# One order table for units, fills and single-engine work in a fused attention and ternary-FFN kernel

## The edit

One table `ORDER` gives, for each of the 16 steps, the order of the score units (0, 1, 2), the bank fills, and the work of single engines (names with a star); each engine runs its part of it. Before, units came first, then fills, then the rest. Banks are now set for each fill by hand. The FFN weights' passes move into iteration -1 and from GpSimd to VectorE, with a fused form. `relu_T` grows from 4 to 8 chunks, so that the wait of an FFN fill is for the image before. Two small layer-norm operations move from GpSimd to VectorE, the constants are zeroed by VectorE, only where they are read, and some GpSimd operations change their order.

```diff
-GENERAL = {
-    0: [("xt0", "next"), ("pv3", "prev"), ("y2", "late")],
-    1: [("xt1", "next"), ("otok3", "prev")],
...
-    7: [("x2t0", "prev"), ("v01", "next"), ("x2t1", "prev")],
-    8: [("ffn0", "prev"), ("ffn1", "prev")],
-    9: [("pv1", "own"), ("ffn2", "prev"), ("mt3", "own")],
-    10: [("otok1", "own"), ("ffn3", "prev"), ("v2", "next")],
-    11: [("ffn4", "prev"), ("ffn5", "prev")],
-    12: [("ffn6", "prev"), ("ffn7", "prev")],
...
-WEIGHTS = {0: ["low_bv"], 1: ["low01"], 2: ["low23"], 3: ["low45"], 4: ["low67"],
-           6: ["w1t0"], 7: ["w1t1"], 8: ["w1t2"], 9: ["w1t3"], 11: ["scale2"],
-           14: ["w2t0", "w2t1"], 15: ["w2t2", "w2t3"]}
-SQUARE_STEPS = {10: 0, 11: 2, 12: 4, 13: 6}
+ORDER = {
+    0: [0, "*wo", "pv3", "xt0", 1, "xt1", 2, "mt1"],
+    1: [0, 1, "otok3", "y2", 2, "low_bv"],
+    2: [0, 1, "ont1", "qk0", 2],
+    3: [0, 1, "proj0", "*scales1", "*tern0", "qk1", "*split", 2],
+    4: [0, "low01", 1, "proj1", "*high0", 2, "*tern1", "pv0"],
+    5: [0, "mt2", "*norm2", 1, "*middle0", 2, "qk2", "*normalize2"],
+    6: [0, "qk3", "otok0", 1, 2],
+    7: [0, "x2t0", "v01", "low23", 1, 2, "*split", "*high1", "x2t1"],
+    8: [0, "*edges", 1, 2, "pv1", "ffn0", "mt3"],
+    9: [0, "w1t0", 1, "*tern2", "ffn1", "low45", "ffn2", "otok1", 2, "*tern3", "low67"],
+    10: [0, 1, "*middle1", "ffn3", "*square0", 2, "*square2"],
+    11: [0, 1, "v2", "*scales2", "ffn4", "w1t1", "ffn5", "*split", "*round2", 2],
+    12: [0, "scale2", 1, "*square4", "ffn6", 2, "ffn7"],
+    13: [0, 1, "*square6", "*round6", 2, "*norm1", "*proj0", "*proj1", "mt0", "pv2", "w1t2"],
+    14: [0, 1, "w1t3", 2, "ont0", "w2t0", "w2t1", "y0", "w2t2"],
+    15: [0, 1, 2, "y1", "*normalize1", "w2t3", "*split", "otok2"],
 }
-BANK_OF = {name: i % BANKS for names in (EVERY, ONCE) for i, name in enumerate(names)}
+BANK_OF = {name: k for k, names in enumerate((
+    "xt0 otok3 mt1 ont1 qk1 proj1 mt2 qk3 x2t0 ffn1 pv1 mt3 otok1 ffn3 v2 ffn5 ffn7 pv2 otok2 y0 low_bv w1t2 scale2 w2t0 w2t2".split(),
+    "pv3 y2 xt1 qk0 proj0 qk2 pv0 otok0 v01 x2t1 ffn0 ffn2 ffn4 ffn6 ont0 mt0 y1 low01 low23 low45 low67 w1t0 w1t1 w1t3 w2t1 w2t3".split(),
+)) for name in names}
...
-            ("load", it < B - 2), ("weights", it == 0))
+            ("load", it < B - 2), ("weights", it == -1))
...
-        relu_T = sb("relu_T", [P, 4, S])
+        relu_T = sb("relu_T", [P, NM, S])
...
-            pool.memset(imgA[:, :, :], 0.0)
-            pool.memset(imgB[:, :, :], 0.0)
-            pool.memset(h_new[:, :, :], 0.0).then_inc(consts_ready, 1)
...
-                wait_alone(pool, moments_done[k], n + 1)
-                pool.tensor_scalar(var_eps[:, k, :], moments[:, k, :, 1], EPS, None, ALU.add)
-                pool.tensor_scalar(neg_mean[:, k, :], moments[:, k, :, 0], -1.0, None, ALU.mult).then_inc(eps_added[k], 1)
...
             def body(it):
                 nxt = it + 1
...
-                if has("weights", it):
-                    ternary_fc((4, 5, 6, 7))
+                if has("load", it):
+                    differences(it + 2)
                 if has("next", it):
                     rest(nxt, 0)
...
-                if has("weights", it):
-                    ternary_proj()
...
-                if isinstance(it, int) and it == -1:
-                    pool.wait_ge(half1_ready, 1)
-                    ternary_fc((0, 1, 2, 3))
                 if has("load", it):
                     make_rstd(0, it + 2)
...
                 if kind == "ffn" and n % 2 == 0:
-                    if not (isinstance(it, int) and it == 1 and n < 4):
-                        wait_alone(act, squares_ready, (it - 1) * 4 + n // 2 - 1)
-                    take(name, it, relu_T[:, n % 4, :], func=ACT.Relu)
+                    if not (isinstance(it, int) and it == 1):
+                        wait_alone(act, squares_ready, (it - 1) * 4)
+                    take(name, it, relu_T[:, n, :], func=ACT.Relu)
...
+                dve.memset(imgA[:, :, IMG:IMG + 1], 0.0)
+                dve.memset(imgB[:, :, IMG:IMG + 1], 0.0)
+                dve.memset(imgB[96:P, 1, 0:IMG], 0.0)
+                dve.memset(h_new[64:P, 2, :], 0.0).then_inc(pads_ready, 1)
...
+            def ternary(w, half, out, i, below):
+                step(dve.tensor_scalar(below, w[:, i, :], half[:, 1, i:i + 1], None, ALU.is_lt))
+                step(dve.scalar_tensor_tensor(out=w[:, i, :], in0=w[:, i, :], scalar=half[:, 0, i:i + 1], in1=below,
+                                              op0=ALU.is_gt, op1=ALU.subtract))
...
             def layer_norm(k, src, n):
...
+                wait_alone(dve, moments_done[k], n + 1)
+                dve.tensor_scalar(var_eps[:, k, :], moments[:, k, :, 1], EPS, None, ALU.add)
+                dve.tensor_scalar(neg_mean[:, k, :], moments[:, k, :, 0], -1.0, None, ALU.mult).then_inc(eps_added[k], 1)
...
             def body(it):
                 for s in range(STEPS):
-                    for unit in UNITS[s % 2]:
-                        scores(it, s // 2, s % 2, *unit)
-                    for name, part in GENERAL[s]:
-                        if has(part, it):
+                    for name in ORDER[s]:
+                        if name in (0, 1, 2):
+                            scores(it, s // 2, s % 2, *UNITS[s % 2][name])
+                        elif name in BANK_OF and has(part_of(name), it):
                             general(name, it)
```

More of the change, by code:

```diff
@@ L66 @@
-WEIGHTS = {0: ["low_bv"], 1: ["low01"], 2: ["low23"], 3: ["low45"], 4: ["low67"],
-           6: ["w1t0"], 7: ["w1t1"], 8: ["w1t2"], 9: ["w1t3"], 11: ["scale2"],
-           14: ["w2t0", "w2t1"], 15: ["w2t2", "w2t3"]}
-SQUARE_STEPS = {10: 0, 11: 2, 12: 4, 13: 6}
-USES = [use for s in range(STEPS) for use in GENERAL[s] + [(name, "weights") for name in WEIGHTS.get(s, ())]]
+ORDER = {
[16 rows of a table added]
+}
+PART_OF = dict(xt="next", mt="own", qk="next", v="next", pv="own", otok="own", ont="own", proj="prev", x2t="prev",
+               ffn="prev", y="prev")
@@ L72, with part_of, kind_of @@
+PART_OF.update(low_bv="weights", low="weights", w1t="weights", scale="weights", w2t="weights")
+def part_of(name):
+    return PART_OF[name] if name in PART_OF else PART_OF[name.rstrip("0123456789")]
+def kind_of(name):
+    return (name[:-1], int(name[-1])) if name[-1].isdigit() else (name, 0)
+USES = [use for s in range(STEPS) for use in [(name, part_of(name)) for name in ORDER[s] if name in BANK_OF]]
 BANKS = 2
-EVERY = [name for name, part in USES if part != "weights"]
-ONCE = [name for name, part in USES if part == "weights"]
@@ L490, in low_squares @@
                     wait_alone(pool, square_high, (it - 1) * 2 + m // 4 + 1)
-                pool.tensor_tensor(act_T[1][:, m:m + 2, :], relu_T[:, m % 4:m % 4 + 2, :],
+                pool.tensor_tensor(act_T[1][:, m:m + 2, :], relu_T[:, m:m + 2, :],
                                    act_T[0][:, m:m + 2, :].bitcast(F32), ALU.subtract).then_inc(squares_ready, 1)
@@ L525, in low_part @@
                                    ALU.subtract).then_inc(low_part_ready, 1)
[L527 to L558, removed]
             def body(it):
@@ L588, in body @@
                     low_part(nxt, 1)
-                if has("weights", it):
-                    ternary_proj()
                 if has("prev", it):
-                    for m in (0, 2, 4, 6):
-                        low_squares(it, m)
-                if isinstance(it, int) and it == -1:
-                    pool.wait_ge(half1_ready, 1)
-                    ternary_fc((0, 1, 2, 3))
+                    low_squares(it, 0)
+                    low_squares(it, 2)
+                    low_squares(it, 4)
+                    low_squares(it, 6)
                 if has("load", it):
@@ L665, in take_general @@
                     take_maxima(name, it, n)
+                if kind == "w1t":
+                    take_wait(act, name, it)
+                    act.activation(w1T[0][:, n // 2, 4 * P * (n % 2):4 * P * (n % 2 + 1)], bank[BANK_OF[name]][:, :],
+                                   ACT.Copy).then_inc(w1T_high, 1)
+                if kind == "w2t":
+                    take(name, it, w2T[:, 2 * n:2 * n + 2, :].rearrange("p m d -> p (m d)"))
                 if kind == "xt":
@@ L683, in square @@
                 step_taken(act, f"ffn{m + 1}", it)
-                two_chunks = relu_T[:, m % 4:m % 4 + 2, :]
+                two_chunks = relu_T[:, m:m + 2, :]
                 if m % 4 == 0:
@@ L711, in body @@
[L711 to L722, removed]
-                    take_wait(act, f"w1t{n}", 0)
-                    act.activation(w1T[0][:, n // 2, m * P:(m + 4) * P], bank[BANK_OF[f"w1t{n}"]][:, :],
-                                   ACT.Copy).then_inc(w1T_high, 1)
-                if s in (14, 15):
-                    for n in (2 * (s - 14), 2 * (s - 14) + 1):
-                        take(f"w2t{n}", 0, w2T[:, 2 * n:2 * n + 2, :].rearrange("p m d -> p (m d)"))
+                    for name in ORDER[s]:
```

(154 more changed lines are left out.)

112 lines of the change are left out of this document (24 added, 88 removed).

## The program it belongs to

```python
h = clip(|x - x_right_down| + |x_down - x_right|, 0, 1)      # 2x2 edge kernels, 256 rows
h = concatenate([h, txt], axis=1)                            # (32, 333, 256)
h = h + attn(layernorm(h))        # softmax(q k^T / 4 - slope_h * |i - j|) v, then W_out, biases
h = h + ffn(layernorm(h))

def bitlinear(x, w):
    scale = clip(mean(|w|, axis=1), 1e-5, None)
    tern = clip(round(w / scale), -1, 1)
    return x @ (tern * scale).T
def ffn(x):
    r = maximum(bitlinear(x, w_fc) + gate * (x @ v.T @ fast_b.T @ u.T), 0)
    return bitlinear(r * r, w_proj)
```

## Where the time went without the edit

| | |
|---|---|
| time, median of 3 | 1974.67 us |
| profiled execution, its own time | 1974.18 us |
| its span, mean granted clock | 1972.4 us, 0.981 |
| TensorE (PE) busy | 1764.0 us, 89% |
| weight loads (PEld) busy | 1386.2 us, 70% |
| VectorE (DVE) busy | 1251.6 us, 63% |
| ScalarE (ACT) busy | 1132.8 us, 57% |
| GpSimd (POOL) busy | 864.8 us, 44% |
| busiest lines in the chain of waits | PE bank L1107 26%, PE slot L1058 10% |

### One profiled run, no edit

The page is one execution under the profiler, slowest core; times in us unless marked ns, Lnnn a source line. Parts: engine busy times, 40 slices in busy tenths (PEclk is TensorE's granted clock), DMA queues, the critical chain, the costliest instruction groups (busy, mean ns, idle before and its releaser), DMA issues.

```text
span 1972.4 us, 51589 instructions
## 1 busy us (share of the span) xinstructions
PE 1764.0 (89%) x15606; PEld 1386.2 (70%) x15606; DVE 1251.6 (63%) x2688; ACT 1132.8 (57%) x2665; POOL 864.8 (44%) x768
## 2 busy tenths in 40 slices
PE   3679999999999999999999999999999999999985
PEld 2457777777777777777777777777777777777764
DVE  4467666666676666666666666666666666666641
ACT  1256665556665565666566666655566655666551
POOL 5754444344444433444434344443444544334312
PEclk9599999999999999999999999999999999999998
DMA  4122222221222222122222212222212222221210
GB/s 115 54 63 63 77 81 79 77 69 56 71 78 77 83 68 75 49 77 83 75 81 68 70 58 75 81 79 77 69 57 70 78 77 83 69 74 49 71 37 14
DMA packets 169074, 138.44 MB, mean 70 GB/s; under 512 B 29673, under 2 KB 160283, under 8 KB 169019
## 3 DMA queue, kind: packets, MB, share of 16 engines
q1 hardware_dynamic: 169040, 138.00, 21.8%
HBM read 22.73 MB, written 10.91 MB: 17 GB/s over the span
## 4 chain that ended last, share of the span: by engine, by line
PE 48%; DVE 17%; issue 14%; ACT 10%; POOL 10%; DVEq 1%; ACTq 0%; POOLq 0%; DMA 0%; SPq 0%
PE bank L1107 26%; PE slot L1058 10%; PE bank L1079 6%; DVE row_max L819 5%; ACT probsT L656 4%; PE slot L1060 3%; POOL act_T_low L491 3%; DVE stats L824 2%; DVE x2T_low L813 2%; PE bank L1099 2%; ACT x L692 2%; POOL var_eps L477 2%; POOL rstd L480 2%; ACT o_normT_high L624 1%; ACT relu_T L687 1%
## 5 line engine op out<-in xcount | busy, mean ns | idle before, releaser
L819 DVE TENSOR_REDUCE row_max<-slot 128x2 f32<-128x666 f32 (+1 forms) x768 | 630.5, 844 | 247.5 <-PE slot L1060 247.4
L656 ACT ACTIVATE probsT<-slot 128x333 f32<-128x333 f32 (+1 forms) x1536 | 580.0, 444 | 304.1 <-PE slot L1060 301.2
L1060 PEld LDWEIGHTS slot<-diagonal,ident_bf 128*128 128x128 bf16 (+1 forms) x3072 | 324.0, 105 | 124.5
L1060 PE MATMUL slot<-diagonal,ident_bf 128*128 128x128 bf16 (+1 forms) x3072 | 406.5, 213 | 0.0
L1058 PE MATMUL slot<-k_aug,q_aug 105*128 105x333 bf16 (+1 forms) x1536 | 353.6, 312 | 49.7 <-ACT probsT L656 37.6
L1058 PE MATMUL slot<-q_aug,k_aug 108*128 108x333 bf16 (+1 forms) x1536 | 350.8, 310 | 4.0 <-DVE row_max L819 4.0
L491 POOL TENSOR_TENSOR act_T_low<-relu_T,act_T_high 128x666 fp32r<-128x666 f32 x128 | 206.1, 1611 | 281.4 <-DVE act_T_high L949 188.3
L1079 PE MATMUL bank<-probsT,v_sb 128*32 128x333 f32 (+1 forms) x3072 | 242.2, 447 | 1.5 <-DVE w1T_low L789 1.1
L1107 PE MATMUL bank<-w2T,act_T_high 128*128 128x256 f32 (+1 forms) x768 | 196.6, 294 | 19.0 <-POOL act_T_low L491 18.4
L517 POOL TENSOR_TENSOR qk<-qk,qk_parts 128x666 f32<-128x666 f32 x64 | 93.5, 1461 | 267.6 <-DVE qk_parts L912 260.7
L565 POOL TENSOR_TENSOR x<-x,h_mid 128x768 f32<-128x768 f32 x32 | 58.1, 1815 | 307.6 <-DVE x L876 307.6
(11 more groups left out here) (127 smaller groups left out, 3324.9 us busy)
## 6 DMA issues: line engine op xcount, KB each, us to landing
q_aug<-qk_parts SPq DMA_DIRECT2D x768, 41.6 KB, 2.2
k_aug<-qk_parts SPq DMA_DIRECT2D x768, 41.6 KB, 2.2
v_sb<-v_next SPq DMA_DIRECT2D x32, 768.0 KB, 4.1
h_old<-h_bias SPq DMA_DIRECT2D x32, 384.0 KB, 2.7
imgA<-x_dram SPq DMA_DIRECT2D x32, 256.0 KB, 3.9
out_dram<-x SPq DMA_DIRECT2D x32, 256.0 KB
imgB<-x_dram SPq DMA_DIRECT2D x32, 128.0 KB, 3.6
imgB<-x_dram SPq DMA_DIRECT2D x32, 112.0 KB, 2.8
```

The lines of the kernel that those rows point to most:

```text
L656: last = act.activation(probsT[0:rows(t), h % RING, t, :], slot[k][0:rows(t), i, 0:S], ACT.Exp, scale=slope(h))
L819: dve.tensor_reduce(row_max[0:rows(t), (p // 2) % 2, t, 2 * (p % 2):2 * (p % 2) + 2], slot[k][0:rows(t), :, 0:S], AX.X, ALU.max).then_inc( ...
L1060: last = pe.matmul(slot[k][0:rows(t), i, here], ident_bf[0:rows(t), 0:rows(t)], diagonal[0:rows(t), int(what == "exp"), 0:rows(t)], start= ...
```

## A guess before measuring

TensorE was taken to bound the kernel from 120 to 1860 us, the first 120 us being bound otherwise. 1974.7 us less 22 for start-up and 29 for the steady part, drain 0, gave 1924 us, range 1892 to 1960 us.

## Timing with the edit

Faster: a run takes 6.3% less time than it did.

The changed kernel takes 1850.60 us (median of 4 runs, 1846.21 to 1852.34), beside 1974.82 us for the kernel before in the same comparison (4 runs). The ratio is 0.9366, 95% interval 0.9348 to 0.9384. The profiled execution took 1851.63 us with a span of 1849.8 us and a mean granted clock of 0.985. Per launch the change saves 124 us; the forecast was 51.

A forecast was written before the change was run, and what follows sets the result against it.

The forecast's parts named there:

- the right sign: Whole launch: faster by over 0.2%, chance 0.89; within 0.2% 0.04, slower 0.07.
- the steady term: 120 to 1860 us: a quarter of TensorE's idle time goes, 1 us in each of 29 stretches, 29 us.
- new collisions: Steady part: new clashes of bank choices, given as why the gain isn't more than 1 us a stretch.
- The drain: End of the launch: perhaps 0 to 3 us gained, counted as 0.
- Start-up: First 120 us: weight passes leave GpSimd, fewer constants, small operations on VectorE; 22 us gained.
- The first transposes: Start-up: fewer constants before the first image load, and var_eps and neg_mean on VectorE, give about 4 us.
- Iteration -1: Start-up: VectorE takes on roughly 20 us of weight work, so this becomes shorter by perhaps 3 us.
- Iteration 0: Start-up: this loses the weight work and its waits, about 15 us gained.
- The larger relu_T: Steady part: eight chunks let FFN fills run without waiting for this image's low squares; no size of its own.
- The rival: Whole launch: later-emptied slots cost 1 us a stretch, start-up gives only 10 us; about 1994 us; chance of slower 0.07.
- The rival's other half: Start-up: VectorE's work in iteration -1 is fully exposed, so start-up gives only 10 us; chance of slower 0.07.

The follow-up runs named there:

- the mixed order: The changed kernel's own order, fills between the units; kept with banks in turns instead of hand-set banks, it took 1910.55 us, 0.9655 of the kernel before.

## Review

### Why the prediction was wrong

The prediction had the right sign and named the right place: in the steady part TensorE bounds the kernel, and nine tenths of what was won there is its idle time. That only idle time could go missed 9.1 us of busy time. The launch took 1850.6 us, below the range of 1892 to 1960 us. The main cause of the measured outcome is that the order table, its banks and the GpSimd order that goes with it remove most of TensorE's waits for slots and banks: 4.11 us idle per image became 1.17, and 58.00 us per image became 54.73. With the old order, bank turns and GpSimd order, and all the rest of the change kept, the kernel took 1953.04 us and 57.71 us per image; 102.4 us of the gain are the table's, with its banks and its GpSimd order. Of those 2.98 us per image the new order gives 1.25 us (with banks in turns the kernel took 1910.55 us, 56.46 us per image) and the hand-set banks 1.73 us, of which 1.5 us is a single wait.

**The step that failed: the size of the steady term.** The prediction said that a quarter of the idle time would go, 1 us in each of 29 stretches, 29 us in all. Over 28 images 82.5 of 115.1 us idle went (72%), and 9.1 us of TensorE's busy time with the same matmuls, for which no run shows the reason: 91.6 us. The quarter rested on no row. The waits of the kernel before were few and came at the same places in each image (one of 1.2 us for a slot, one of 0.9 us for x2T_low, two of 0.3 to 0.5 us for o_norm), and the diff moved a unit or another fill in front of most of them. Taken wait by wait, these alone are 2.9 of the 4.1 us (an estimate: 5.8 us of waits in 120 us). The doubt about "new collisions" was sound as a mechanism, but small where it counted: in the changed kernel two new waits of 0.7 and 0.3 us per image remain. With the new order and banks in turns 1.73 us per image came back (56.46 us), 1.5 us of it in one wait. There the odd count of 37 fills per iteration gives the last fill of an iteration and the first of the next the same bank, with one unit between them; the hand-set banks part the two.

**The drain.** It was counted as 0, with 0 to 3 us possible. It gave 13.7 us (152.11 to 138.38 us). With the old orders it gave 0.5 us, so this is the table's gain too: the last images run through the same steps.

**Start-up.** The prediction said 22 us, measured are 17.3 us at the first mark. That this lies near is luck: two of its parts missed in opposite directions. The first transposes start 1.8 us earlier (22.19 to 20.39 us), not 4. Iteration -1 became 7.8 us longer (from 46.8 to 54.6 us between the transposes of images 0 and 1), where 3 us less was forecast: TensorE's weight transposes and low-rank products moved into it, and TensorE waited four times, 2.2 to 4.2 us each, for VectorE's weight results. Iteration 0 became 22.2 us shorter (67.8 to 45.6 us), where 15 us were forecast. With the old orders 12.3 us of the 17.3 remain, so about 5 us of the start-up gain are the table's.

**The larger relu_T.** The prediction put it among the causes, without a price. It is worth 0.46 us per image, 12.8 us per launch, in the new order: with 4 chunks the kernel took 1863.35 us.

**The rival.** The other side, 1994 us, needed an order that lets the readers of slots and banks come later. That mechanism exists, and is larger than the 1 us per stretch it was given: with the same work in the same steps but the three units first, and the split of the maxima ahead of VectorE's read of v, the kernel took 2094.88 us, 63.11 us per image. The changed table does not do this. The rival's other half, VectorE's weight work exposed in iteration -1, did come in part: that iteration grew by 7.8 us, and the next more than made up for it.

What stays open: the table differs from the old one in which step a fill is in, in what stands between fills inside it, and in where VectorE's own work stands. With units first in the new steps and banks in turns the kernel needs 61.48 us per image, and 57.71 us with the old table, its units first too, and the old GpSimd order. But 2.2 of these 3.8 us are the wait for v2 behind the split of the maxima, which the old table doesn't have, as v2 is in another step there. So it isn't shown whether the new steps gain or lose by themselves. The new table with the old GpSimd order was not tried, nor the old steps with fills between the units, nor units first with the split left late, nor turns unbroken from one iteration to the next.

### What to carry to other kernels

Where an engine that bounds the kernel waits a few times per iteration, always at the same places, price a new order wait by wait: name each wait, look up what the diff puts in front of it, and count it gone or kept, rather than taking a share of the idle time. An order, its buffer assignment and the streams of the side engines are one object: here the hand-set banks alone, taken out of the whole, lost 1.7 us per image, the place of fills and of VectorE's split inside the steps 8.4 us, and the old order with the side engine's new one was slower than the kernel before (2053.26 us). Where buffers take turns by a fixed list in a loop, count the uses: with an odd count, 37 here, two neighbours share a buffer at the turn of the loop, and that cost 1.5 us per image. For work of the first iteration that moves to a faster engine, look at what then waits for that engine: iteration -1 grew by 7.8 us although each pass became shorter.

### What the runs showed of the hardware

**A tiny VectorE operation can last as long as GpSimd's.** With units first, VectorE's max_rest of 128x12 elements, two operands in SBUF, took 1.53 us at 982.70 us where its median in the kernel before is 0.171 us. It began 0.10 us after GpSimd's act_T_low and ended with it (984.23 and 984.21 us). The Trainium skill, "SBUF — State Buffer", section "Who interferes with whom", says that a VectorE instruction with two SBUF inputs contends with a GpSimd instruction that reads SBUF, and that the shared port pair is an exclusive lock. The trace agrees with it. In start-up of the kernel after, a VectorE pass that reads one tile lengthens too: the first pass over a chunk takes 1.17 us beside GpSimd's differences and 0.35 us at other times:
```profile
32.25 1.08 POOL L503 TENSOR_TENSOR edges<-imgA,imgB 128x512 f32<-128x512 f32 x1 [7.08 <-issue]
```
```profile
31.41 0.35 DVE L741 TENSOR_SCALAR relu_T<-w_nat,half 128x256 f32<-128x256 f32 x1
...
32.31 1.17 DVE L741 TENSOR_SCALAR relu_T<-w_nat,half 128x256 f32<-128x256 f32 x1
```

**Where TensorE waits longer, its clock can fall as well.** Before and after, the granted clock is 1.00 in the middle part. With units first its mean there is 0.96. Windows of 4 us of that variant (stretch, length, busy us and instructions of TensorE, weight loads, VectorE, ScalarE and GpSimd, granted clock, DMA share, GB/s):
```profile
328.00:332.00 4.00, 1.87 (x18) 1.35 (x17) 1.74 (x5) 3.33 (x9) 1.78 (x3) 1.00 0.18 55
332.00:336.00 4.00, 3.22 (x18) 2.92 (x17) 2.92 (x8) 1.14 (x4) 0.00 (x0) 0.56 0.39 139
336.00:340.00 4.00, 4.00 (x30) 2.16 (x32) 2.17 (x3) 2.22 (x4) 0.21 (x1) 0.59 0.22 67
340.00:344.00 4.00, 4.00 (x38) 2.92 (x31) 0.83 (x1) 2.50 (x7) 4.00 (x3) 1.00 0.11 32
```
TensorE had waited 2.13 us for a slot, until 331.06 us, and was busy for 1.87 us of that window; then it ran for most of two windows at the lower level, 1.2 of 2.4 GHz. A wait as long isn't always followed by a fall: after one of 2.14 us, until 965.72 us, the granted clock stayed at 1.00, and what makes the difference stays open. Its busy time over the 28 images is 1578.5 us there and 1499.9 us in the kernel after, for the same matmuls: 2.8 of the 8.4 us per image are busy time, and with it partly clock.

**Neighbouring fills in one bank cost time when too little stands between them.** The Trainium skill, "Perfetto Trace Analysis", section "Matmuls", advises that independent groups rotate through banks so that one is emptied while the next is filled. The runs agree: with units first, turns were 1.6 us per image faster than the hand-set banks, and in the mixed order the largest wait with banks in turns, 1.5 us, is at the one place where two neighbours share a bank. The kernel after has seven pairs of neighbours in one bank, all with units between them, and TensorE waits at only one of them, 0.3 us (x2t1 after v01).
